# One product instruction for a group in place of two, and three small copies moved from VectorE to ScalarE

## The diff under test

The seven product tiles of a group come from one VectorE instruction in place of two. It multiplies both left layouts with all four right ones, which makes eight tiles; the eighth is not read by anything. `z` holds eight tiles a group for it. The addition that makes part 0 of `z_top`, and all copies of `x_bd` but the two of the first tile, are ScalarE activations now, placed after the chunks of groups 14, 6 and 11.

```diff
--- before.py
+++ after.py
@@ -146,7 +146,7 @@
         x_bd = sb("x_bd", [P, GPT, F])
 
         x_lay = sb("x_lay", [P, 2, NA + NB, QC])
-        z = sb("z", [P, 2, KT, PAIR * P])
+        z = sb("z", [P, 2, NA * NB, PAIR * P])
         x1_hi = sb("x1_hi", [P, 4 * P], F32R)
         x1_lo = sb("x1_lo", [P, 4 * P], F32R)
 
@@ -447,6 +447,23 @@
                                                scale=x_bd[:, i, j:j + 1])
                 ins.then_inc(s_scaled, 1)
 
+            def res0_copy(t):
+
+                wait(act, s_res0, t, PPT, PPT)
+                wait(act, s_h1p, t, 1, 0)
+                nc.scalar.activation(z_top[:, 0, :], res0[:, :], ACT.Identity, bias=b0_16[:, 0:1]).then_inc(s_ztop0, 1)
+
+            def x_bd_copy(t, half):
+
+                wait(act, s_xt, t, 2, 1 + half)
+                g0 = half * GPT // 2
+                wait(act, s_scaled, t, GPT * AC, AC * (g0 - GPT // 2))
+                wait(act, s_steps, t, GPT * STEPS, STEPS * (g0 - GPT // 2))
+                for n in range(2):
+                    wait(act, s_diag[n], t, 16 * GB * QUARTERS // 2, 16 * GB * (half - 1))
+                nc.scalar.copy(x_bd[:, g0:g0 + GPT // 2, :],
+                               misc[:, 0:GPT // 2 * F].rearrange("p (g f) -> p g f", f=F)).then_inc(s_xbd, 1)
+
             def res1_copy(t):
 
                 wait(act, s_gc, t, GPT, GPT)
@@ -509,6 +526,12 @@
                                 g_copy(t, i - 2)
                             elif not first:
                                 g_copy(t - 1, GPT - 2 + i)
+                    if i == X_BD_PLACES[1] and not first:
+                        x_bd_copy(t, 1)
+                    if i == X_BD_PLACES[0] and not last:
+                        x_bd_copy(t + 1, 0)
+                    if i == GPT - 2:
+                        res0_copy(t)
                     if not first:
                         if i == 3:
                             relu1(t - 1)
@@ -546,15 +569,11 @@
 
         @block.vector
         def _(dve):
-            def x_bd_copy(t, half, bank=misc):
-
-                wait(dve, s_xt, t, 2, 1 + half)
+            def x_bd_first(half):
+
+                dve.wait_ge(s_xt, 1 + half)
                 g0 = half * GPT // 2
-                wait(dve, s_scaled, t, GPT * AC, AC * (g0 - GPT // 2))
-                wait(dve, s_steps, t, GPT * STEPS, STEPS * (g0 - GPT // 2))
-                for n in range(2):
-                    wait(dve, s_diag[n], t, 16 * GB * QUARTERS // 2, 16 * GB * (half - 1))
-                src = bank[:, 0:GPT // 2 * F].rearrange("p (g f) -> p g f", f=F)
+                src = two_banks[half][:, 0:GPT // 2 * F].rearrange("p (g f) -> p g f", f=F)
                 nc.vector.tensor_copy(x_bd[:, g0:g0 + GPT // 2, :], src).then_inc(s_xbd, 1)
 
             def wrap():
@@ -571,10 +590,10 @@
                 cols = slice(i % QG * P, (i % QG + 1) * P)
                 lay = x_lay[0:KR, q % 2, :, cols]
                 to = z[0:KR, i // PAIR % 2, :, i % PAIR * P:(i % PAIR + 1) * P]
-                nc.vector.tensor_tensor(to[:, 0:NB, :], lay[:, 0, :].unsqueeze(1).broadcast_to([KR, NB, P]),
-                                        lay[:, NA:NA + NB, :], ALU.mult)
-                nc.vector.tensor_tensor(to[:, NB:KT, :], lay[:, 1, :].unsqueeze(1).broadcast_to([KR, KT - NB, P]),
-                                        lay[:, NA:NA + KT - NB, :], ALU.mult).then_inc(s_z, 1)
+                nc.vector.tensor_tensor(to.rearrange("r (m n) c -> r m n c", m=NA),
+                                        lay[:, 0:NA, :].unsqueeze(2).broadcast_to([KR, NA, NB, P]),
+                                        lay[:, NA:NA + NB, :].unsqueeze(1).broadcast_to([KR, NA, NB, P]),
+                                        ALU.mult).then_inc(s_z, 1)
 
             def res0_sum(t, pair):
 
@@ -633,22 +652,12 @@
                         x1_low(t, (i + 1) // PAIR)
                     if before:
                         multiply_add(*before, 2)
-                    if i == GPT - 1:
-
-                        wait(dve, s_res0, t, PPT, PPT)
-                        wait(dve, s_h1p, t, 1, 0)
-                        nc.vector.tensor_scalar(z_top[:, 0, :], res0[:, :], b0_16[:, 0:1], None,
-                                                ALU.add).then_inc(s_ztop0, 1)
                     if i % PAIR == PAIR - 1 and not (last and i + 1 >= GPT):
                         res0_sum(t, (i + 1) // PAIR)
                     if before:
                         multiply_add(*before, 3)
                         multiply_add(*before, 4)
                         x2_sum(*before)
-                    if i == X_BD_PLACES[1] and not first:
-                        x_bd_copy(t, 1)
-                    if i == X_BD_PLACES[0] and not last:
-                        x_bd_copy(t + 1, 0)
 
             nc.vector.memset(wt1_dense[:, :], 0.0).then_inc(s_pad, 1)
             nc.vector.memset(dense[:, :], 0.0).then_inc(s_pad, 1)
@@ -681,7 +690,7 @@
                 products(0, i + 1)
                 if i == 0:
                     for half in range(2):
-                        x_bd_copy(0, half, two_banks[half])
+                        x_bd_first(half)
                 else:
                     x1_low(0, 0)
                     res0_sum(0, 0)
```

## What the kernel has to compute

```python
def _cin_layer(X0, Xi, W, b):            # H = 128 outputs, 39 x Fi pairs of fields
    H = W.shape[0]
    F0_, Fi = (X0.shape[1], Xi.shape[1])
    Wr = W.reshape(H, F0_, Fi)
    return jnp.einsum('hjk,bjd,bkd->bhd', Wr, X0, Xi) + b[None, :, None]
...
e = jnp.stack([tbl_0[ids[:, 0]], ..., tbl_38[ids[:, 38]]], axis=1)   # (1024, 39, 16)
# layer 0: Xi = e; layers 1 and 2: Xi is the output of the layer before
# each layer's output is summed over d (16) and kept: z is (1024, 384)
h = jnp.concatenate([z, dense_ctx], axis=1)                          # (1024, 400)
h = jnp.maximum(h @ W_top1 + b_top1, 0.0)                            # 512
h = jnp.maximum(h @ W_top2 + b_top2, 0.0)                            # 256
y = h @ W_top3                                                       # 1
```

## Baseline

| | before |
|---|---|
| time, median of 3 runs | 1381.02 us (1380.62 to 1381.43) |
| the profiled execution's own time | 1379.27 us |
| its span in the profile | 1377.5 us |
| TensorE matmuls busy | 1299.1 us, 94% |
| VectorE busy | 1147.7 us, 83% |
| GpSimd busy | 1026.8 us, 75% |
| ScalarE busy | 847.8 us, 62% |

### Its profile

One profiled execution on the slowest core, in us unless ns is written; L12 is line 12 of the kernel. 1 busy time (PEld: TensorE's weight loads), 2 busy tenths in 40 slices (PEclk: granted clock), 3 DMA queues, 4 the chain that ended last, 5 costly groups with the idle time before them and its releaser, 6 DMA issues.

```text
span 1377.5 us, 22775 instructions
## 1 busy us (share of the span) xinstructions
PE 1299.1 (94%) x6256; PEld 1070.9 (78%) x6256; DVE 1147.7 (83%) x2999; ACT 847.8 (62%) x2833; POOL 1026.8 (75%) x850
## 2 busy tenths in 40 slices
PE   0689999999999999999999999999999999999998
PEld 0577777887788777887778878887788877788887
DVE  2269999689986999779996899969997799968984
ACT  1156676566656666566665667656665667656772
POOL 7778888678876788677886788867886778845661
PEclk9899999999999999999999999999999999999999
DMA  6121221112111221113210221111211122101000
GB/s 228 35 64 48 46 73 46 30 31 63 47 47 45 37 63 40 32 45 67 52 47 19 41 64 47 48 44 30 61 40 42 45 57 61 42 13 38 6 2 0
DMA packets 100328, 64.91 MB, mean 47 GB/s; under 512 B 70821, under 2 KB 77069, under 8 KB 99525
## 3 DMA queue, kind: packets, MB, share of 16 engines
q1 hardware_dynamic: 89513, 60.70, 16.6%
q0 software_dynamic: 10688, 2.76, 2.5%
HBM read 14.02 MB, written 2.24 MB: 12 GB/s over the span
## 4 chain that ended last, share of the span: by engine, by line
PE 70%; DVE 14%; POOL 9%; issue 4%; ACT 1%; DMA 0%; POOLq 0%; DVEq 0%; ACTq 0%
PE y_act L744 23%; PE y_dve L744 22%; PE cin L735 12%; DVE parts L612 7%; PE misc L778 5%; POOL parts L381 5%; PE g_ps L768 3%; DVE z L576 3%; POOL emb_first L368 3%; DVE z L574 2%; POOL emb L368 2%; PE misc L789 1%; ACT scaled L445 1%; PE misc L799 1%; DVE z_top L640 1%
## 5 line engine op out<-in xcount | busy, mean ns | idle before, releaser
L445 ACT ACTIVATE scaled<-y_act,x_bd 128x128 f32<-128x128 f32 x2560 | 723.7, 373 | 434.9 <-PE y_act L744 421.6
L612 DVE SCALAR_TENSOR_TENSOR parts<-y_dve,x_bd,parts 128x128 f32<-128x128 f32 x2432 | 663.9, 338 | 152.2 <-PE y_dve L744 138.8
L381 POOL TENSOR_TENSOR parts<-parts,scaled 128x512 f32<-128x512 f32 x384 | 533.6, 1390 | 128.6 <-ACT scaled L445 111.3
L368 POOL DMA_INDIRECT emb<-in_tbl,ids_tile x295 | 290.5, 985 | 51.8 <-POOL parts L381 26.4
L744 PE MATMUL y_act<-w_hi,x_hi 128*128 128x512 f32 x640 | 321.1, 502 | 1.8 <-DVE x_lo L595 1.2
L744 PE MATMUL y_dve<-w_hi,x_hi 128*128 128x512 f32 (+1 forms) x640 | 287.3, 449 | 25.2 <-DVE parts L612 24.1
L735 PE MATMUL cin<-z,w 117*128 117x256 f32 (+1 forms) x896 | 267.5, 381 | 0.0
L381 POOL TENSOR_TENSOR parts<-scaled 128x512 f32<-128x512 f32 x128 | 165.1, 1290 | 129.9 <-ACT scaled L445 52.5
L744 PE MATMUL y_act<-w_hi,x_lo 128*128 128x512 f32 x640 | 252.2, 394 | 0.0
L744 PE MATMUL y_act<-w_lo,x_hi 128*128 128x512 f32 x640 | 250.5, 391 | 0.0
L744 PE MATMUL y_dve<-w_hi,x_lo 128*128 128x512 f32 (+1 forms) x640 | 244.5, 382 | 0.0
(11 more groups left out here) (91 smaller groups left out, 756.9 us busy)
## 6 DMA issues: line engine op xcount, KB each, us to landing
x_lay<-x_f SPq DMA_DIRECT2D x558, 78.0 KB
emb<-in_tbl,ids_tile POOLq DMA_INDIRECT x295
x_diag<-x_bd SPq DMA_DIRECT2D x256, 9.8 KB
g_sb<-in_w_t SPq DMA_DIRECT2D x1, 2496.0 KB, 13.0
w<-in_w_t SPq DMA_DIRECT2D x1, 2496.0 KB, 18.8
turned<-emb SPq DMA_DIRECT2D x7, 312.0 KB, 5.2
x_f<-turned SPq DMA_DIRECT2D x7, 312.0 KB
x_f<-turned SPq DMA_DIRECT2D x7, 128.0 KB
```

The source lines that it names most:

```text
L368: nc.gpsimd.indirect_dma_start(out=to[:, f * D:(f + 1) * D], out_offset=None, in_=tables[f], in_offset=bass.IndirectOffsetOnAxis(ap=indice ...
L381: nc.gpsimd.tensor_tensor(out_, a, b, ALU.add).then_inc(s_pool, 1)
L445: ins = nc.scalar.activation(to[:, k * H:(k + 1) * H], y_act[(AC * i + m) % ACT_BANKS][:, k * H:(k + 1) * H], ACT.Copy, scale=x_bd[:, i, j ...
L612: nc.vector.scalar_tensor_tensor(out=acc, in0=bank[:, k * H:(k + 1) * H], scalar=x_bd[:, i, j:j + 1], in1=acc, op0=ALU.mult, op1=ALU.add). ...
```

## Expected

TensorE, 94% busy, was taken as the bound, with its waits for VectorE the limit of the gain. VectorE loses about 9 us a tile; about 21 us of 24 to 36 were counted on, from 1381 to 1360 us, range 1347 to 1375.

## Measured

Change in run time: -1.5%.

The changed kernel takes 1360.69 us (median of 4 runs, 1359.22 to 1361.89) beside 1380.82 us (1380.51 to 1381.43) for the kernel before in the same job: ratio 0.9853, 95% interval 0.9836 to 0.9870, 20.1 us less. The profiled execution's span is 1358.9 us, 18.6 us less than before. TensorE's busy time is nearly the same (1295.6 us), VectorE's fell by 41.5 us and GpSimd's rose by 37 us.

The account below looks back on a forecast made before the run.

Parts of the forecast that it names:

- TensorE sets the pace, and its waits for banks of `y_dve` are what can be won: After the first gathers TensorE is busy 94% of the span; it waits 24.1 us for VectorE's multiply-adds to free banks.
- At most 24 to 36 us can be won: TensorE's waits for VectorE: 24.1 us direct, about 36 us from weight loads less run-ahead; the most a faster VectorE gives.
- One instruction of 1024 columns needs 1.23 us undisturbed: VectorE's merged product instruction, without waiting, takes about 1.23 us, the same as the two shortest before, 683 and 545 ns.
- One wait for each group in place of two, 1.75 us, 0.45 us saved: VectorE's products of a group: 1.75 us with one wait, against 2.2 us with two; 7 us a tile saved.
- The moved copies take 2.2 us a tile off VectorE: Moving z_top and x_bd copies to ScalarE takes 1.3 and 0.9 us a tile off VectorE.
- About 21 us of the 24 to 36 will be won: Gain counted on from TensorE's waits; waits of uneven groups and those set by GpSimd's additions remain.
- The strongest other side: the longer product instruction keeps GpSimd out, 0.1 us a group, 1394 us: GpSimd's additions, kept out 1.23 us at a stretch, lose 0.1 us in each of 128 groups: 1394 us; slower given 0.06.

## Afterwards

### Why the prediction was right

The prediction was 1360 us, range 1347 to 1375 us, and the kernel took 1360.7 us, 20.1 us less than before. The size was reached partly by luck, as the terms below show. The main cause of the outcome: VectorE's product instructions wait, inside their recorded durations, for GpSimd's addition under way, and one instruction waits once where two waited twice; with the product instruction merged alone the kernel took 1369.2 us, 13 us less. The rest is mostly the same wait in a third place, the small `z_top` addition: with only that and the `x_bd` copies moved to ScalarE the kernel took 1373.1 us, 9 us less.

- *TensorE sets the pace, and its waits for banks of `y_dve` are what can be won.* Right. TensorE's own busy time hardly moved (1299.1 to 1295.6 us), while its waits for VectorE's multiply-adds fell from 24.1 to 8.6 us and those of its weight loads from 49.8 to 28.4 us. The 20.1 us won lie between the two drops, 15.5 and 21.4 us.
- *At most 24 to 36 us can be won.* Borne out: with half of the products left out as well the kernel took 1350.2 us, 32.2 us below the kernel before measured beside it, and with half of GpSimd's additions left out the kernel before took 1347.6 us, 33.5 us below. TensorE then waited 1.3 and 0.7 us for VectorE's multiply-adds.
- *One instruction of 1024 columns needs 1.23 us undisturbed.* Right: the shortest took 1.21 us, and the two of before 0.68 and 0.54 us. Without waiting, the merged form has no advantage; the eighth, unused tile costs what the second instruction's fixed part saves.
- *One wait for each group in place of two, 1.75 us, 0.45 us saved.* The mechanism was right and the size off: 1.88 us, 0.30 us saved, 4.9 us a tile and not 7. The second wait, 0.50 us on average, did go. But the wait that remains grew from 0.46 us (1.14 - 0.68) to 0.67 us (1.88 - 1.21). In both traces 116 of the 128 groups began their products while an addition was running; what was left of the addition then was 0.64 us on average before and 0.86 us after. Why VectorE now comes earlier in GpSimd's addition was not tried.
- *The moved copies take 2.2 us a tile off VectorE.* Right in VectorE's busy time: 8 additions of 1.31 us and 14 copies of 0.47 us make 17 us. With the products that is 56 us of durations, 7 us a tile where 9 were forecast (busy time fell by 41.5 us only, mostly because neighbouring instructions overlap a little in the records and fewer of them overlap now). Underrated in effect: they are under a quarter of the forecast work and gave 9 us alone. The `z_top` addition stood where TensorE waited longest: with the products merged alone, TensorE still waited 17.0 us, of which six waits of 1.56 to 1.59 us, 9.4 us, stood some 3 us behind that addition in six of the eight tiles; with the copies moved as well these six are gone, the sum is 8.6 us and the longest wait 0.7 us. So the `z_top` addition carries most of it; the `x_bd` copies were not moved without it.
- *About 21 us of the 24 to 36 will be won.* This came within 1 us, but it was chosen below the limit and not worked out from the terms. One term was forecast too large (the products) and the effect of another too small (the copies), so that the sum fits better than its parts: that much is luck.
- *The strongest other side: the longer product instruction keeps GpSimd out, 0.1 us a group, 1394 us.* The hold was real and larger than supposed. GpSimd's additions into `parts` grew from 1390 to 1501 ns, 43 us in all or 0.34 us a group. It did not turn the result, because GpSimd had idle time to take most of it: its idle time before additions fell from 258.5 us (128.6 + 129.9) to 204.7 us (113.5 + 91.2), its wait for VectorE's sum of `parts` from 49.8 to 13.2 us. With the products merged alone GpSimd was just as busy (1063.2 us) and the kernel 13 us faster. That the hold cost nothing is not shown: VectorE's waits for GpSimd's additions grew from 11.3 to 19.5 us.

That it is the number of instructions that counts, and not the work, its layout or the moves, is shown by the changed kernel with its eight tiles made by two instructions of 512 columns: 1382.5 us, ratio 1.0002 to the kernel before, with 2.42 us of products a group in place of 1.88; of these 0.54 us, 0.15 us is the second instruction's own time and the rest more waiting. That the wait is for GpSimd's additions is shown by halving them: with them halved in the kernel before, the longest second product instruction went from 1.65 to 1.10 us, and the median of the first from 0.95 to 0.68 us.

The Trainium skill, page "SBUF — State Buffer", section "SBUF: two separate sides", says that VectorE and GpSimd share one pair of ports as an exclusive lock, which a VectorE instruction needs in a 2-port mode, or with two SBUF inputs against a GpSimd instruction that reads SBUF: whichever starts first holds it for the whole instruction and the other fully blocks. The traces agree: the first product instruction of the kernel before ended 0.55 us (0.545 to 0.562) after the addition under way in all 116 groups, whatever was left of it, the merged one 1.09 us (1.079 to 1.096), and an addition issued behind the merged product took up to 2.11 us in place of 1.30. The Trainium skill, same page, section "Who interferes with whom", says that `tensor_reduce` never contends on this chip. The traces agree: the summing of `parts` took 1306 ns on average in the 44 groups of the kernel before where it overlapped an addition by more than 0.1 us, and 1296 ns in the other 84.

### What to carry to other kernels

Where VectorE and GpSimd both work on SBUF, look at the spread of an instruction's duration and not at its mean: instructions of the same shape with very different durations can mean a wait that no list of waits shows, and it is counted as busy time. Each VectorE instruction with two SBUF inputs can pay that wait anew. Here one longer instruction was cheaper than two, even with some unused work in it, and GpSimd had idle time to take most of the longer hold; a tiny SBUF-to-SBUF operation ahead of work that TensorE waited for was better placed on ScalarE. Where nothing was waited for, one instruction (1.21 us) and two (0.68 + 0.54 us) took the same time.

### What the runs showed of the hardware that was not expected

An SBUF-to-SBUF addition of 128 columns with a per-partition bias on VectorE took 1.29 to 1.30 us in six of eight tiles of the kernel before, a GpSimd addition having begun 0.1 us earlier, and 0.87 us in the last tile, where it began 0.51 us into an addition. With the products merged alone it took 0.27 us in the first tile, where no addition was under way; on ScalarE the same operation took 0.42 us, 0.46 at most. VectorE's multiply-adds, with one input in PSUM and one in SBUF, showed no such spread (325 to 353 ns over all 2432 of them). GpSimd's own gathers did not hold the products back either: the four first product instructions of the kernel before that began while a gather was being issued took 0.69 us on average, against 0.68 us with GpSimd idle. The small addition is another matter: in the first tile of the kernel before it began 0.54 us into a gather, 0.45 us before the next GpSimd addition, and ended only 0.09 us after that addition, 1.84 us in all, while the one of 0.27 us began 0.08 us into a gather. When a gather holds it back and when not was not tried.
